# A gated cross-attention block with eight experts: the last routing table in units of 64 rows

## The chip, the cores and the metric

One core of a Trainium2 chip runs the whole kernel. The time is the device time of one execution in microseconds (us). TensorE is called PE, its weight loads PEld; VectorE is DVE, ScalarE is ACT, GpSimd is POOL, and SP is the engine that issues most of the DMAs. An engine that has to wait is released by a semaphore.

## The reference, cut to what matters

The first half computes, for each of 2 x 1024 tokens and each of 77 context rows, a score from a tanh over 256 features (`h`), and from the softmax of the scores a gate for the token. The second half is a mixture of eight experts of which each token uses two.

```python
h = jnp.tanh(txt_proj[:, None, :, :] + feat_proj[:, :, None, :] + b)   # 1024 x 77 x 256 for each of 2
rho = jnp.einsum('bftd,d->bft', h, w[:, 0])                            # masked, softmax, two gates
x = x + jnp.tanh(g_xattn[0]) * (w_s * features + b_s)
...
logits = jnp.einsum('bsd,ed->bse', x, router_w)                        # 8 experts, top 2
for eid in range(8):
    w = jnp.sum(jnp.where(idx == eid, vals, 0), axis=-1)
    h = jax.nn.gelu(x_flat @ w1[eid].T, approximate=False)             # 256 -> 1024
    out = out + w[:, None] * (h @ w2[eid].T)                           # 1024 -> 256
```

Everything is computed in fp32.

## The kernel before, in words

The 2048 tokens are taken in four quarters of 512. A quarter's tanh is cut into 40 blocks (`NBLK`), each with four context rows and half of the features. For a block DVE writes sums of token and context features into one of eight slots of `hbuf` (`sum_block`, line 975), POOL adds one of the four sums in blocks 1 to 6 of the quarters 1 to 3 (line 571), ACT takes the tanh of the sums in one instruction (line 663), and PE multiplies by the score weights (line 773). The table `OWN` says how many of a block's four sums ACT makes by itself, as the bias of a tanh of 512 columns (line 669); DVE then leaves those out. For line 773 the four context rows of a block go to four column groups of 32 of the PE array, and each reads another 512 columns of `hbuf`.

When a quarter's scores are complete, a chain of small steps (`settle`) computes gates, the router, and where each token's row goes in a scratch in DRAM that is sorted by expert. It runs on DVE between the sums of the next quarter, at the block numbers of `DVE_S`, and begins with `scores_out` (line 994) at block 3, which waits for PE's last product of the quarter. POOL scatters the rows (line 586). `ranks` and `table` then fill a routing table: an entry names the first row of a tile and its expert. Tables 0 to 2 have 5, 6 and 8 entries, which can be filled whatever the routing is. The last table takes all that is left, in whole tiles of 128 rows of one expert; `worst_case` gives 21 entries, so that there are 40 tiles (`NT`).

A tile i goes through these steps:

- SP loads the tile's rows (`xs_load`, line 449) into one of four places, and the expert's `w1`, 1 MB (`w1_load`, line 462), into one of two places, or for the tiles 16 to 18 into slots of `hbuf` that the tanh no longer uses. All eight `w2` lie in SBUF.
- The rows are turned, by PE for the first 20 tiles (line 796) and by 16 transposes of DVE (line 1145) from then on. `x_out` also takes the token numbers and the gates out of the rows (lines 1150 to 1154) and waits there for the addition of tile i-4.
- `up`: 16 matmuls, each with a 128x128 block of `w1` as weights and the 128 turned rows moving (line 812). The result is already turned, with the hidden units on the partitions. ACT takes the GELU (line 692).
- `down`: 8 matmuls with 128x128 blocks of that result as weights and 256 columns of `w2` moving (line 824).
- DVE scales by the gate (`y_out`, line 1161), after the addition of tile i-2 has ended.
- POOL adds the 128 rows to the output with an indirect DMA (`add`, line 596). An addition waits until the one before it has landed, as two tiles may hold the same token.

Tiles 0 to 18 are placed by hand among the tanh blocks (`UP`, `DOWN`, `GELU`, `XOUT` and so on). From tile 19 on, PE runs `up(i)` and then `down(i-1)`, a step for each tile; four steps stand in a loop that runs four times. In a step DVE runs `y_out(i-1)` and then `x_out(i+2)`.

Of the kernel before, what the change touches and what calls it, by code (L numbers as in the profile page):

```python
# [48 lines left out]

def worst_case():  # L50
# [13 lines left out]
    return SURE + max((2 * NTOK - P * SURE + w + E * (P - 1)) // P for w in lost)  # L64


NT = worst_case()
NT_LAST = NT - SURE
TABLES = TABLES + (NT_LAST,)

# [7 lines left out]
SPARE = 3  # L78


def in_register(eng, value):

    return value if isinstance(value, int) else eng.to_reg(value)
# [24 lines left out]
class Link:  # L108
# [5 lines left out]
    def __call__(self, ins, first=None):  # L114
# [5 lines left out]
        if first:  # L120
            value = in_register(self.eng, value)
            self.eng.wait_ge(*first)
# [3 lines left out]
def flamingo_moe(nc, x, ctxT, mask, columns, scalars, Ws, W, router, w1, w2, out):  # L126
    with ExitStack() as ctx:
# [59 lines left out]
        tokid = sb("tokid", [P, NTOK // P], I32)  # L187
        iota8 = sb("iota8", [P, E])
        iotan = sb("iotan", [P, NT_LAST])
# [3 lines left out]
        full = sb("full", [P, E])  # L193
        key = sb("key", [P, E])
# [10 lines left out]
        owns = sb("owns", [P, 2, NT_LAST, 2 * E])  # L205
        what = sb("what", [P, 2, NT_LAST, 2 * E])
        tabf = sb("tabf", [P, 2, NT_LAST])
        tab_e = sb("tab_e", [P, NT], I32)
        tab_r = sb("tab_r", [P, NT], I32)
        tab_o = sb("tab_o", [P, NT, E])  # L210
# [14 lines left out]
        xn = rows[:, :, 0:D]  # L225
        scratch = nc.dram_tensor("row_scratch", [NROWS, ROW], F32, kind="Internal").ap()
# [65 lines left out]
        w1_in = [sem("w1_in0"), sem("w1_in1")]  # L292
        spare_in = [sem("spare_in" + str(n)) for n in range(SPARE)]
# [10 lines left out]
        POOL_CONSTS = 11  # L304
# [67 lines left out]
        for name, places in (("x", XOUT), ("y", YOUT)):  # L372
            for i, g in enumerate(places):
# [8 lines left out]
        GPSIMD_SUMS = (1, 2, 3, 4, 5, 6)  # L382
# [6 lines left out]
        def by_gpsimd(q, k):  # L389

            return q > 0 and k in GPSIMD_SUMS

        WARM = 12
        QUADS = (NT - 1 - (SURE + 1)) // 4
        LOOP_END = SURE + 1 + 4 * QUADS
# [4 lines left out]
        def w1_at(i):  # L400

            if isinstance(i, int) and SURE - SPARE <= i < SURE:
                return hbuf[:, i - SURE + SPARE].rearrange("p (c u) m -> p c (u m)", c=DC)
            return w1_st[:, i % 2]

        @block.sync
        def _(sp):
# [37 lines left out]
            def xs_load(i, slot4):  # L445
                if not (isinstance(i, int) and i < 4):
                    sp.wait_ge(meta_ok, 2 * i - 6)
# [796 lines left out]
```

## Time and profile before

| | |
|---|---|
| median of 3 runs | 551.93 us (551.43 to 552.13) |
| the profiled execution | 550.95 us, span 549.0 us |
| PE busy | 501.2 us (91%) |
| DVE, ACT, POOL busy | 406.3, 354.7, 170.8 us |
| last `up` + `down` pair begins, span ends | about 530 and 549 us |

A busy time is the time in which an engine had at least one instruction in work. The chain of waits goes back from the last instruction, at each step to what released it. In a list of groups, the numbers behind the bar are the busy time, the mean duration of one instruction in ns, and the idle time before it with what ended it. A line of code is given as L824. Each fp32 matmul has two records, except for a PE transpose, which has one.

### The profile page before, as it was taken

How to read it: one execution, taken by the hardware profiler on the slowest of the kernel's cores; microseconds unless marked ns; L12 is line 12 of the kernel's file. 1: busy time of each engine (PE TensorE's matmuls, PEld its weight loads, DVE VectorE, ACT ScalarE, POOL GpSimd, SP SyncE). 2: the span in 40 equal slices, each digit the busy share in tenths (PEclk: the TensorE clock that was granted, in tenths of full speed). 3: DMA queues.
4: the chain of work that ended last, by engine and by line, in shares of the span. 5: the costliest groups of instructions: out<-in, count | busy, mean ns of one | idle time of the engine just before them, and what ended most of it. 6: DMA issues, size and time to landing. Idle time of an engine off the chain costs nothing.

```text
span 549.0 us, 10419 instructions
## 1 busy us (share of the span) xinstructions
PE 501.2 (91%) x3392; PEld 330.0 (60%) x3393; DVE 406.3 (74%) x1441; ACT 354.7 (65%) x331; POOL 170.8 (31%) x114
## 2 busy tenths in 40 slices
PE   7898888567999888999999999999999999999993
PEld 6442222104454443555555555788999999999992
DVE  4999997899874898894698986583566666666630
ACT  1899999999999999999799998331111111111110
POOL 2000007060039171059257444054222222222222
PEclk9699999878999999999999999999999999999999
DMA  4104930046322046133374443838566666666541
GB/s 137 40 0 159 423 119 1 0 161 231 126 78 86 11 162 208 50 117 107 87 211 132 136 145 107 325 81 270 164 179 183 187 177 179 188 189 188 178 103 19
DMA packets 32832, 77.48 MB, mean 141 GB/s; under 512 B 4471, under 2 KB 25591, under 8 KB 26647
## 3 DMA queue, kind: packets, MB, share of 16 engines
q1 hardware_dynamic: 24848, 67.22, 35.0%
q0 software_dynamic: 7344, 9.72, 9.7%
q8 instruction: 23, 0.38, 0.3%
q14 instruction: 18, 0.15, 0.1%
q10 hardware_dynamic: 599, 0.02, 0.1%
HBM read 60.65 MB, written 16.29 MB: 140 GB/s over the span
## 4 chain that ended last, share of the span: by engine, by line
PE 55%; ACT 24%; POOL 6%; DVE 5%; issue 5%; DMA 3%; SPq 0%; POOLq 0%; DVEq 0%; ACTq 0%
PE h_ps L812 21%; PE y_bank L824 20%; ACT hbuf L663 18%; PE rho L773 10%; ACT hbuf L669 5%; POOL row_scratch L586 3%; POOL hbuf L571 2%; DMA out<-y_sb,meta 2%; DVE hbuf L975 1%; POOL out L596 1%; PE misc L753 1%; DMA w_st<-in_w 1%; PE h_ps L718 1%; PE xsT_bank L796 1%; ACT hgT L692 1%
## 5 line engine op out<-in xcount | busy, mean ns | idle before, releaser
L663 ACT ACTIVATE hbuf<-hbuf 128x2048 f32<-128x2048 f32 (+3 forms) x160 | 238.7, 1548 | 13.8 <-DVE hbuf L975 13.8
L975 DVE TENSOR_SCALAR hbuf<-featT,txtb 128x512 f32<-128x512 f32 x490 | 208.5, 493 | 0.4
L773 PE MATMUL rho<-hbuf,wpad 128*32 128x512 f32 x1232 | 165.5, 622 | 29.5 <-ACT hbuf L669 19.3
L596 POOL DMA_INDIRECT out<-y_sb,meta x40 | 95.8, 2394 | 232.8 <-DMA out<-y_sb,meta 124.6
L812 PEld LDWEIGHTS h_ps<-xsT,w_st 128*128 128x128 f32 x1184 | 139.2, 194 | 27.3 <-issue 23.9
L824 PE MATMUL y_bank<-w_sb,hgT 128*128 x640 | 149.2, 383 | 1.8 <-DVE y_sb L1161 1.7
L812 PE MATMUL h_ps<-xsT,w_st 128*128 128x128 f32 x1184 | 144.4, 279 | 4.0 <-DMA w_st<-in_w 1.4
L692 ACT ACTIVATE hgT<-h_ps 128x1024 f32<-128x1024 f32 x40 | 40.8, 1019 | 148.7 <-PE h_ps L812 148.7
L824 PEld LDWEIGHTS y_bank<-w_sb,hgT 128*128 128x128 f32 x640 | 117.3, 190 | 31.3 <-issue 17.6
L773 PEld LDWEIGHTS rho<-hbuf,wpad 128*32 128x32 f32 x1232 | 30.5, 110 | 116.6 <-ACT hbuf L669 44.5
L1145 DVE STREAM_TRANSPOSE xsT<-xs 32x64 f32<-32x64 f32 x320 | 75.3, 235 | 4.1
L669 ACT ACTIVATE hbuf<-featT,txtb 128x512 f32<-128x512 f32 x108 | 71.8, 710 | 0.0
L1161 DVE TENSOR_SCALAR y_sb<-y_bank,meta 128x256 f32<-128x256 f32 x40 | 19.3, 482 | 64.2 <-PE y_bank L824 60.1
L586 POOL DMA_INDIRECT row_scratch<-rows,slot x32 | 34.4, 1074 | 32.3 <-DVE slot L1083 23.8
L571 POOL TENSOR_SCALAR hbuf<-featT,txtb 128x512 f32<-128x512 f32 x18 | 30.3, 2091 | 18.5 <-DVE featT L967 18.5
L1139 DVE COPY xsT<-xsT_bank 128x256 f32<-128x256 f32 x20 | 8.4, 422 | 22.4 <-PE xsT_bank L796 22.4
L562 POOL TENSOR_TENSOR rstd<-var,negh 128x4 f32<-128x4 f32 x4 | 4.6, 1160 | 58.4 <-DVE var L947 58.4
L753 PE MATMUL misc<-hgT,W_sb 128*128 128x512 f32 x32 | 15.6, 614 | 0.8 <-DVE hgT L963 0.8
L576 POOL TENSOR_TENSOR rstd<-var,negh 128x4 f32<-128x4 f32 x4 | 4.2, 1040 | 30.2 <-DVE var L1024 30.2
L994 DVE TENSOR_SCALAR tmp<-rho,mcol 128x512 f32<-128x512 f32 x4 | 3.0, 751 | 13.2 <-PE rho L773 13.2
L753 PEld LDWEIGHTS misc<-hgT,W_sb 128*128 128x128 f32 x32 | 5.5, 189 | 10.3 <-issue 8.2
L812 PEld LDWEIGHTS h_ps<-xsT,hbuf 128*128 128x128 f32 x96 | 11.3, 192 | 0.2
(135 smaller groups left out, 222.7 us busy)
## 6 DMA issues: line engine op xcount, KB each, us to landing
w_st<-in_w SPq DMA_DIRECT2D x37, 1024.0 KB, 4.9
w_sb<-in_w SPq DMA_DIRECT2D x8, 1024.0 KB, 14.1
xs<-row_scratch SPq DMA_DIRECT2D x40, 132.5 KB, 4.5
row_scratch<-pad SPq DMA_DIRECT2D x33, 132.5 KB, 21.2
hbuf<-in_w SPq DMA_DIRECT2D x3, 1024.0 KB, 7.6
x_res<-in_x SPq DMA_DIRECT2D x4, 512.0 KB, 5.9
out<-x_res SPq DMA_DIRECT2D x4, 512.0 KB, 5.0
hgT<-in_x SPq DMA_DIRECT2D x3, 512.0 KB, 3.7
```

The source lines that it names most:

```text
L571: g.tensor_scalar(hbuf[:, k % HB, j, :], featT[:, c, q, :], txtb[:, c, q // 2, CG * r + j:CG * r + j + 1], None, ALU.add).then_inc(pool_su ...
L586: g.indirect_dma_start(out=scratch, out_offset=bass.IndirectOffsetOnAxis(ap=slot[:, k, t:t + 1], axis=0), in_=rows[:, t, :], in_offset=Non ...
L596: g.indirect_dma_start(out=out, out_offset=bass.IndirectOffsetOnAxis(ap=meta[:, slot4, 0:1].bitcast(I32), axis=0), in_=y_sb[:, slot4 % 2, ...
L663: ins = s.activation(h, h, ACT.Tanh)
L669: ins = s.activation(hbuf[:, k % HB, j, :], featT[:, c, q, :], ACT.Tanh, bias=txtb[:, c, bb, CG * r + j:CG * r + j + 1])
L692: s.activation(hgT[:, par].rearrange("p c k -> p (c k)"), h_ps[:], ACT.Gelu).then_inc(hg_ok, 1)
L753: ins = t.matmul(misc[e][:], W_sb[:, c, e * P:(e + 1) * P], xnT[:, c, :], start=(c == 0), stop=(c == DC - 1))
L773: ins = t.matmul(rho[q % 2][32 * j:32 * j + 32, :], wpad[:, c, 31 - r:63 - r], hbuf[:, k % HB, j, :], start=(k == 0), stop=(last and c == ...
L812: ins = t.matmul(h_ps[:, k * P:(k + 1) * P], at[:, c, k * P:(k + 1) * P], xsT[:, par, c, :], start=(c == 0), stop=(c == DC - 1))
L824: ins = t.matmul(y_ps, hgT[:, par, c, :], w2_sb[:, bass.ds(e, 1), c, :], start=(c == 0), stop=(c == HC - 1))
L975: ins = v.tensor_scalar(hbuf[:, k % HB, j:j + 1, :], featT[:, c, q:q + 1, :], txtb[:, c, bb, CG * r + j:CG * r + j + 1], None, ALU.add)
L1145: ins = v.transpose(xsT[d:d + SQ, slot4 % 2, :, b:b + SQ], xs[b:b + SQ, slot4, 0:D].rearrange("p (c k) -> p c k", c=DC)[:, :, d:d + SQ])
```

## The change

The last table is counted in pieces of 64 rows. `worst_case` is computed with pieces, and gives 18 tiles in place of 21: 14 whole ones as before, and 4 mixed ones (`MIX`: tiles 24, 27, 30, 33) whose two halves of 64 rows may belong to two experts. There are 37 tiles.

A mixed tile needs two `w1` and a second `w2`, each loaded into a slot of `hbuf`. Its `up` has the rows as weights (128x64) and 512 columns of `w1` moving, each half in a column group of 64 of the PE array, 8 matmuls in all; the result has the rows on the partitions. After GELU PE turns it with 8 transposes into the two score banks, DVE copies it from there in two copies, and `down` takes 64 columns of it as weights for each half, 16 matmuls of 256 columns. POOL adds a mixed tile with two indirect DMAs, one after the other: the first 64 rows, and then all 128 with the first half's row numbers pointing behind the output.

ACT's own sums (`OWN`) fall from 28 to 20 in each of the quarters 1 to 3, and DVE makes those 8. The loops are written out, `up` and `down` have one form for all tiles, and PE reads an expert's number right before `down` in place of before the block or the `up` ahead of it. SP's order is changed around the new loads.

```diff
+PIECE = 64
+PIECES = P // PIECE
...
-    return SURE + max((2 * NTOK - P * SURE + w + E * (P - 1)) // P for w in lost)
+    pieces = max((2 * NTOK - P * SURE + w + E * (PIECE - 1)) // PIECE for w in lost)
+    return -(-pieces // PIECES)
+NLAST = worst_case()
+MIXED = E * (PIECES - 1) // PIECES
+WHOLE = NLAST - MIXED
+SPOTS = WHOLE + PIECES * MIXED
+NT = SURE + NLAST
+MIX = tuple(SURE + 5 + 3 * n for n in range(MIXED))
+def kept_in(s, n):
+    return (SPARE + 3 * s + n) % HB
...
         OWN = tuple(tuple(map(int, q)) for q in ("3332201001001001001001001001001001001001",
-               "3222222333111100000000000000000000000000",
-               "3222222333111100000000000000000000000000",
-               "3222222333111100000000000000000000000000"))
+               "1002222331111100000000000000000000000000",
+               "1002222331111100000000000000000000000000",
+               "3000222331111100000000000000000000000000"))
...
+            def mixed_weights(*which):
+                for m in which:
+                    for n in range(PIECES):
+                        at = entry(MIX[m]) + n
+                        e = sp.value_load(tab_e[0:1, at:at + 1], min_val=0, max_val=E - 1)
+                        free(kept_in(m, n), m)
+                        sp.dma_start(w1_all[:, kept_in(m, n)], w1[:, bass.ds(e, 1)].rearrange(
+                            "p o c m -> p (o c) m")).then_inc(mixed_in[m], 16)
+                    free(kept_in(m, PIECES), m)
+                    sp.dma_start(w2_all[:, kept_in(m, PIECES)], w2[:, bass.ds(e, 1)].rearrange(
+                        "p o c d -> p (o c) d")).then_inc(mixed_in[m], 16)
+            def free(slot, m):
+                before_it = [k for k in range(m) for n in range(3) if kept_in(k, n) == slot]
+                if before_it:
+                    sp.wait_ge(y_ps_ok, MIX[before_it[-1]] + 1)
...
+            rows_of(22)
+            mixed_weights(0)
+            weights_of(21)
+            rows_of(23)
+            weights_of(22)
+            rows_of(24)
+            weights_of(23)
+            mixed_weights(1)
+            rows_of(25, 26)
+            weights_of(25)
+            rows_of(27)
+            weights_of(26)
+            mixed_weights(2)
...
+                if mixed(i):
+                    m = MIX.index(i)
+                    pool.wait_ge(added, adds_to(i - 1) + 16)
+                    g.indirect_dma_start(
+                        out=out, out_offset=bass.IndirectOffsetOnAxis(ap=late_id[:, m:m + 1], axis=0),
+                        in_=y_sb[:, slot4 % 2, :], in_offset=None, compute_op=ALU.add).then_inc(added, 16)
...
+            def up_mixed(i):
+                pe.wait_ge(xsT_ok, i + 1)
+                pe.wait_ge(mixed_in[MIX.index(i)], 16 * (PIECES + 1))
+                pe.wait_ge(hg_ok, i)
+                for m in range(H // QT):
+                    for c in range(DC):
+                        for n in range(PIECES):
+                            at = slice(n * PIECE, (n + 1) * PIECE)
+                            ins = t.matmul(h_ps[at, m * QT:(m + 1) * QT], xsT[:, i % 2, c, at],
+                                           w1_all[:, kept_in(MIX.index(i), n), c, m * QT:(m + 1) * QT],
+                                           start=(c == 0), stop=(c == DC - 1), skip_group_check=True)
+                ins.then_inc(h_ps_ok, 1)
+            def turn_mixed(i):
+                pe.wait_ge(hg_ok, i + 1)
+                for k in range(HC):
+                    ins = t.transpose(rho[k // 4][:, k % 4 * P:(k % 4 + 1) * P], h_rows[:, k * P:(k + 1) * P], ident[:])
+                    if k % 4 == 3:
+                        ins.then_inc(turned_ps_ok, 1)
+            def down_mixed(i):
+                expert(i)
+                pe.wait_ge(turned_ok, 2 * (MIX.index(i) + 1))
+                pe.wait_ge(y_ok, i)
+                for c in range(HC):
+                    t.matmul(y_ps[0:PIECE, :], hgT[:, i % 2, c, 0:PIECE], w2_sb[:, bass.ds(experts[i], 1), c, :],
+                             start=(c == 0), stop=(c == HC - 1), skip_group_check=True)
+                    ins = t.matmul(y_ps[PIECE:P, :], hgT[:, i % 2, c, PIECE:P],
+                                   w2_all[:, kept_in(MIX.index(i), PIECES), c, :],
+                                   start=(c == 0), stop=(c == HC - 1), skip_group_check=True)
+                ins.then_inc(y_ps_ok, 1)
...
+            for i in range(SURE, NT):
+                first_part(i)
+                second_part(i - 1)
+                if mixed(i):
+                    turn_mixed(i)
+            second_part(NT - 1)
...
+            def mixed_out(i):
+                for m in range(2):
+                    dve.wait_ge(turned_ps_ok, 2 * MIX.index(i) + m + 1)
+                    v.tensor_copy(hgT[:, i % 2, HC // 2 * m:HC // 2 * (m + 1), :].rearrange("p c k -> p (c k)"),
+                                  rho[m][:]).then_inc(turned_ok, 1)
...
+            for i in range(SURE, NT):
                 y_out(i - 1, (i - 1) % 4)
+                if mixed(i):
+                    mixed_out(i)
                 if i < NT - 2:
+                    x_out(i + 2)
```

## Rows read from the trace of the kernel before

**Rows 1.** The page's 40 slices: busy tenths of PE and of the DMA engines, and GB/s

```profile
PE   7898888567999888999999999999999999999993
...
DMA  4104930046322046133374443838566666666541
GB/s 137 40 0 159 423 119 1 0 161 231 126 78 86 11 162 208 50 117 107 87 211 132 136 145 107 325 81 270 164 179 183 187 177 179 188 189 188 178 103 19
```

**Rows 2.** Stretches: length, busy PE, PEld, DVE, ACT, POOL, then granted clock, DMA share, GB/s

```profile
200.00:300.00 100.00, 94.14 (x682) 51.07 (x682) 82.32 (x276) 96.23 (x90) 45.44 (x24) 1.00 0.45 133
...
401.03:408.06 7.03, 7.03 (x50) 6.62 (x49) 4.36 (x19) 1.02 (x1) 1.80 (x2) 1.00 0.62 189
```

**Rows 3.** Chain of waits in order of time: start, length, engine, tile, line, records

```profile
302.85 1.00 PE rho L773 x8
...
305.77 2.71 PE rho L773 x24
...
314.11 1.92 PE y_bank L824 x8
...
403.33 3.57 PE h_ps L812 x32
406.90 3.46 PE y_bank L824 x16
```

**Rows 4.** Timeline of PE: start, length, line, operation, in brackets idle time before it

```profile
349.78 0.60 PE L781 MATMUL misc<-ident,tmp 128*128 128x128 f32 x4
...
377.02 0.38 PE L796 MATMUL xsT_bank<-ident,xs 128*128 128x128 f32 x2
```

**Rows 5.** Timeline of DVE in one step

```profile
403.61 0.48 DVE L1161 TENSOR_SCALAR y_sb<-y_bank,meta 128x256 f32<-128x256 f32 x1 [2.43 <-PE y_bank L824]
404.01 3.97 DVE L1145 STREAM_TRANSPOSE xsT<-xs 32x64 f32<-32x64 f32 x16
```

**Rows 6.** Groups of instructions by form

```profile
L663 ACT ACTIVATE hbuf<-hbuf 128x2048 f32<-128x2048 f32 x94 | 171.7, 1901 | 3.2 <-DVE hbuf L975 3.2
L663 ACT ACTIVATE hbuf<-hbuf 128x1536 f32<-128x1536 f32 x23 | 33.9, 1472 | 0.0
L975 DVE TENSOR_SCALAR hbuf<-featT,txtb 128x512 f32<-128x512 f32 x490 | 208.5, 493 | 0.4
L967 DVE COPY featT<-misc 128x512 f32<-128x512 f32 x8 | 5.5, 692 | 1.4 <-PE misc L753 1.3
L994 DVE TENSOR_SCALAR tmp<-rho,mcol 128x512 f32<-128x512 f32 x4 | 3.0, 751 | 13.2 <-PE rho L773 13.2
L824 PEld LDWEIGHTS y_bank<-w_sb,hgT 128*128 128x128 f32 x640 | 117.3, 190 | 31.3 <-issue 17.6
```

**Rows 7.** Timeline of POOL: additions, with the idle time before each

```profile
383.21 1.57 POOL L596 DMA_INDIRECT out<-y_sb,meta  x1 [5.34 <-DMA out<-y_sb,meta]
...
394.13 1.55 POOL L596 DMA_INDIRECT out<-y_sb,meta  x1 [3.09 <-DMA out<-y_sb,meta]
...
407.64 1.55 POOL L596 DMA_INDIRECT out<-y_sb,meta  x1 [5.23 <-DMA out<-y_sb,meta]
...
531.40 1.55 POOL L596 DMA_INDIRECT out<-y_sb,meta  x1 [2.85 <-DMA out<-y_sb,meta]
```

**Rows 8.** Timeline of SP: issue of DMAs

```profile
375.89 4.08 SPq L462 DMA_DIRECT2D w_st<-in_w  x2
...
408.21 0.33 SPq L462 DMA_DIRECT2D w_st<-in_w  x1
```

**Rows 9.** Timeline of ACT at the start of two quarters

```profile
109.22 0.63 ACT L663 ACTIVATE hbuf<-hbuf 128x512 f32<-128x512 f32 x1 [0.62 <-DVE hbuf L975]
...
171.49 1.94 ACT L669 ACTIVATE hbuf<-featT,txtb 128x512 f32<-128x512 f32 x3
173.33 1.05 ACT L663 ACTIVATE hbuf<-hbuf 128x1024 f32<-128x1024 f32 x1
```

**Rows 10.** Timeline of DVE at the start of quarter 2

```profile
173.96 0.75 DVE L994 TENSOR_SCALAR tmp<-rho,mcol 128x512 f32<-128x512 f32 x1 [1.61 <-PE rho L773]
```

More of the change, by code:

```diff
@@ L63, in worst_case, with mixed, entry, adds_to @@
         lost = after
-    return SURE + max((2 * NTOK - P * SURE + w + E * (P - 1)) // P for w in lost)
-NT = worst_case()
-NT_LAST = NT - SURE
-TABLES = TABLES + (NT_LAST,)
+    pieces = max((2 * NTOK - P * SURE + w + E * (PIECE - 1)) // PIECE for w in lost)
[5 more added lines that the diff above has]
+NT = SURE + NLAST
+TABLES = TABLES + (SPOTS,)
+NTAB = SURE + SPOTS
+SPARE = 3
+MIX = tuple(SURE + 5 + 3 * n for n in range(MIXED))
+def mixed(i):
+    return i in MIX
+def entry(i):
+    if mixed(i):
+        return SURE + WHOLE + PIECES * MIX.index(i)
+    return i - sum(j < i for j in MIX)
+def adds_to(i):
+    return 16 * (1 + sum(PIECES if mixed(j) else 1 for j in range(i + 1)))
+def kept_in(s, n):
+    return (SPARE + 3 * s + n) % HB
+def home(i):
+    return 2 + i - SURE + SPARE if SURE - SPARE <= i < SURE else i % 2
+def same_home(i):
+    return [j for j in range(i) if not mixed(j) and home(j) == home(i)]
+def landed(i):
+    return sum(16 * (PIECES if mixed(j) else 1) for j in range(i % 4, i + 1, 4))
 CAP = NTOK + P
@@ L387, in summed, with pooled, pooled_until @@
             return n, n - min(OWN[q][k], n - 1)
-        def by_gpsimd(q, k):
-            return q > 0 and k in GPSIMD_SUMS
+        def pooled(q, k):
+            return BY_GPSIMD[q][k]
+        def pooled_until(g):
+            return sum(sum(quarter) for quarter in BY_GPSIMD[:g // NBLK]) + sum(BY_GPSIMD[g // NBLK][:g % NBLK + 1])
         WARM = 12
-        QUADS = (NT - 1 - (SURE + 1)) // 4
-        LOOP_END = SURE + 1 + 4 * QUADS
         SQ = 32
@@ L464, in rows_of @@
             def rows_of(*tiles):
                 for i in tiles:
-                    xs_load(i, i % 4)
+                    if i >= 4:
+                        sp.wait_ge(meta_ok, 2 * i - 6)
+                    for n in range(PIECES if mixed(i) else 1):
+                        at = slice(n * PIECE, (n + 1) * PIECE) if mixed(i) else slice(0, P)
+                        r = sp.value_load(tab_r[0:1, entry(i) + n:entry(i) + n + 1], min_val=0, max_val=NROWS - P)
+                        sp.dma_start(xs[at, i % 4, :], scratch[bass.ds(r, at.stop - at.start), :]).then_inc(
+                            xs_in[i % 4], 16)
@@ L604, in _ @@
             add(0, 0)
-            sums(2)
+            sums(81, 82, 83, 84, 85, 86)
             add(1, 1)
@@ L689, in gelu @@
                 act.wait_ge(h_ps_ok, i + 1)
-                if not (isinstance(i, int) and i < 2):
+                if mixed(i):
+                    s.activation(h_rows, h_ps[:], ACT.Gelu).then_inc(hg_ok, 1)
+                    return
+                if i >= 2:
                     act.wait_ge(y_ps_ok, i - 1)
@@ L881, in _ @@
                 block_of(min(g // NBLK, NQ), g - NBLK * min(g // NBLK, NQ))
[L882 to L890 removed]
+            for i in range(SURE, NT):
+                first_part(i)
+                second_part(i - 1)
+                if mixed(i):
+                    turn_mixed(i)
+            second_part(NT - 1)
         @block.vector
```

326 lines of the change are left out of this document (175 added, 151 removed).

## The prediction, made before the changed kernel ran

> **What bounds the kernel now.** I read the slices first: PE is at 9 tenths and more in almost every slice, and in the last third, where the tiles of the last table run, the DMA engines are at 6 [rows 1]. The stretches say what that means: between 200 and 300 us ACT is busy 96.23 of 100 and PE 94.14, so ACT's tanh sets the pace there with PE close behind; in one step of the last table PE is busy 7.03 of 7.03 us at granted clock 1.00 (2.4 GHz), the others far less [rows 2]. The chain of waits then shows the price of a step: an `up` of 3.57 and a `down` of 3.46 follow one another with nothing between, 7.03 us a tile [rows 3]. There are 21 such tiles, 147.6 us, so a tile taken away is worth 7.03 us as long as PE stays the one that ends last.
>
> **The change part by part.**
>
> *Three tiles fewer.* 3 x 7.03 = 21.1 us go.
>
> *Four tiles become mixed.* The trace has no matmul in column groups of 64, but it has groups of 32: a block of `rho` is four matmuls of 512 columns. One block takes 1.00 us in the chain, three take 2.71 [rows 3], so a further block costs (2.71 - 1.00) / 2 = 0.855, and 0.145 is paid on entering. One `down` matmul of 256 columns over the whole array takes 3.46 / 8 = 0.43, so a single matmul of 512 takes about 0.86: the four groups run at once, in the time of one. I take it that two groups of 64 do too. Then `up` of a mixed tile is four pairs of 512 columns, 4 x 0.855 = 3.42, and `down` eight pairs of 256, 8 x 0.43 = 3.46. A half `down` after `rho` takes 1.92 where half of 3.46 is 1.73 [rows 3], so leaving narrow groups costs 0.19 and a visit 0.145 + 0.19 = 0.335; a mixed tile makes two visits, 0.67. The turn is eight transposes: four took 0.60 and two 0.38 [rows 4], so 0.11 each and 0.88 in all. The sum is 3.42 + 3.46 + 0.67 + 0.88 = 8.43, or 1.40 over a whole tile, and 5.6 us for four. The ends: if the halves ran one after the other, 8 x 0.855 + 16 x 0.43 + 0.88 + 0.67 = 15.3, which is 33 us more for four; if visits and turn cost nothing, 6.88, which is 0.6 us less. I take 8.43, as the block of `rho` is the same kind of instruction.
>
> *What hides behind it, and what is late next.* GELU of a mixed tile has the 3.46 us of `down(i-1)` ahead of the turn. On DVE, `y_out` and 16 transposes end at 404.01 + 3.97 = 407.98 [rows 5], and the `up` that needs them begins 7.03 after the one at 403.33, at 410.36: 2.4 us of room. `mixed_out` puts two copies of 692 ns [rows 6] ahead of the transposes, and they wait some 0.6 for the turn to end, 2.0 us in all, while the turn moves PE's need back by 0.88. So 1.3 us of room stay, and this costs nothing; if it were gone, each of four tiles would pay what is missing.
>
> *One more addition for each mixed tile.* Additions run one after the other. Alone one takes 3.09 + 1.55 = 4.64 or 2.85 + 1.55 = 4.40 us; beside a load of `w1` it takes 5.23 + 1.55 = 6.78 [rows 7]. The queue behind a late addition is `x_out` and `y_out` on DVE, and PE waits for these. Before, the last table had one addition for each 7.03 us. Now 14 x 7.03 + 4 x 8.43 = 132.1 us hold 22 of them, 6.0 each. And there is more traffic to meet: 1 MB takes 1.049 / 423 GB/s = 2.5 us of all 16 engines at the rate of the fullest slice [rows 1]. A step's DMA share is 0.62 of 7.03, 4.36 us [rows 2]; three steps with a mixed tile among them have two loads more and half or one addition more, 3 x 4.36 + 5.0 + 0.9 = 19.0 of 22.5 us, a share of 0.84. If six in ten additions meet a load, they take 4.5 + 0.6 x 2.3 = 5.9 on average, and fit. I take nothing for it; the ends are nothing, and all 22 at 6.85, 150.7 us, 18.6 more than PE needs.
>
> What three loads in a row do to an addition is not in the trace. The addition before the one at 383.21 took 5.34 and some 1.57 more, 6.9 in all [rows 7], with two loads issued around its start [rows 8], hardly more than beside one. The Trainium skill, "DMA: Bandwidth & Descriptors", Queues, rings and completion order, has each DMA engine turn from one queue to the next after a packet, so that a second and third load would not be waited for. By this the price of a burst stays at 6.9; without it, an addition behind three loads would take up to 4.5 + 3 x 2.4 = 11.7, and four of these 19 us more. This leaves the sum and makes the rival below less likely.
>
> *SP's new order.* The second `w2` of the third mixed tile waits until `down` of tile 24 has ended, and the rows of tile 28 stand behind it. They are needed about one step later and have at most two loads of 2.5 us ahead of them, so I take nothing, with up to 2 us for each of the last two mixed tiles as the other end.
>
> *ACT's own sums.* Three of them take (173.33 - 171.49) / 3 = 0.61 us each [rows 9]; widening the joint tanh by 512 columns costs 1901 - 1472 = 429 ns [rows 6]. Eight fewer in each of three quarters save 24 x 0.18 = 4.4 us of ACT. DVE gets eight sums of 208.5 / 490 = 0.43 more, 3.4 us a quarter. Six of them (four in quarter 3) stand ahead of L994, where DVE waits for PE: 13.2 us in four times [rows 6], the shortest 1.61 [rows 10]. So 2.6 us are mostly hidden, with 0.9 uncovered in quarter 2. The last two stand at block 9, where ACT already waits for DVE, 0.62 us [rows 9]: 0.85 late in each quarter. Faster ACT work ahead of it brings the `settle` chain forward by about as much. The ends are 4.4 us saved and 3 x 0.85 + 0.9 = 3.5 lost; I take 0.8 saved, as the row at 109.22 says that DVE sets the pace just there.
>
> *The rest.* PE's read of the expert number now stands right before `down`. PE's weight loads of `down` stood idle for 17.6 us in 40 tiles with nothing to wait for [rows 6], 0.44 each; twice that in the nine `down` of the stretch where PE is the bound would be 4 us, nothing where the queue ahead of it is full. I take nothing. The written-out loops gain nothing, as the steps had no gap, and the larger table is one entry more.
>
> **The sum.** -21.1 + 5.6 - 0.8 = -16.3 against the profiled execution's 550.95, hence 534.6; the median of the runs is 0.98 above that execution, so I expect 535.6.
>
> **The rivals.**
>
> *A: the additions become the chain.* For it: 6.0 us each is all there is, one beside a load takes 6.78, and the share of DMA rises. Against: before, they caught up within one addition once a load was missing (4.40 at 531.40). With eight in ten meeting a load they take 6.4, 141 us in place of 132: -16.3 + 8.7 = -7.6, about 544.
>
> *B: the halves of a mixed tile do not run at once.* The place is PE in tiles 24, 27, 30 and 33. A mixed tile of more than 7.03 + 21.9 / 4 = 12.5 us turns the gain into a loss; one after the other it takes 15.3, which gives -21.9 + 33 = +11, about 563. For it: nothing of this width is in the trace. Against: four groups of 32 run at once.
>
> *C: the weight loads come to stand alone.* Loads of a mixed tile, 16 and 32 records, would not run under the matmuls of the other half: 48 loads of 6.62 / 49 = 0.135 us [rows 2] are 6.5 us a tile and 26 in all, for some 562. Against: in the same row the loads fill 6.62 us beside 7.03 of matmul that use the same rows of the array. The Trainium skill, "TensorE: Matmul & The Clock Gate", Part 3, says that a weight load runs under a matmul only where the row group differs. Both halves use all rows, so by that C would hold; the trace speaks against it.
>
> *D: the change of `OWN` pays in full,* and DVE is hidden: 3.6 us more, 532.
>
> *E: the last table is not the end.* If ACT's part loses 3.5 us and SP's order 4, 544; this is near A and counted with it.
>
> **How the numbers follow.** My forecast, 532 to 540, has 0.69; A and E 0.16, between 540 and 547; D down to 530 0.06; B 0.03, C 0.02; all additions beside loads (18.6 - 16.3, some 554) 0.02; an outcome within 0.2% 0.02. The range that holds 8 in 10 goes from 530.5 to 546, the forecast's own from 532 to 540. About 0.2% is what a measurement of this kernel can tell from no change. Faster has 0.91, the same 0.02, slower 0.07.
>
> **What would show it.** A mixed step in the chain of waits of 8.4 us, with `up` near 3.5, `down` near 3.6 and a turn near 0.9; PE busy in all of the last table without idle time before L824's and L812's successors; additions of 4.4 to 7 us and none later than two steps; quarters 1 and 2 shorter by a few tenths each. It is wrong if mixed steps are over 10 us, if `y_out` waits for an addition and PE for `y_out`, or if the first 345 us change by more than 3.

## The result, and the profile after

The changed kernel takes 543.72 us in the median of five runs (539.94 to 545.2), the kernel before 551.84 on the same chip (550.46 to 552.13). The ratio is 0.9856, with a 95% interval of 0.9823 to 0.9888. So the change gains 8.1 us, half of the 16.3 that were forecast. The time lies inside the range, but where rival A was priced (about 544), not in the forecast's own 532 to 540.

The profiled execution is the shortest of the five: 539.94 us, span 538.2. The other four are 3.7 to 5.3 us longer, with a mean granted clock of 0.967 to 0.971 where this one had 0.974, and they have no trace; so what follows accounts for the best case. The page's slices of PE and DMA after the change, to be held against [rows 1]:

```profile
PE   7897879668999988999989999999799999799992
...
DMA  4104930046323047133376344736988979565512
GB/s 140 41 0 163 426 126 1 1 161 236 129 79 88 12 163 214 42 129 99 99 201 158 125 142 118 273 93 220 348 268 293 301 231 330 136 185 149 148 21 28
```

Where the DMA engines stood at an even 6 in the last third, they now swing between 9 and 5, and PE is no longer at 9 throughout. The chain that ended last, by engine and then by line:

```profile
ACT 34%; DMA 27%; PE 21%; issue 7%; DVE 5%; POOL 5%; POOLq 0%; DVEq 0%; ACTq 0%
ACT hbuf L767 28%; DMA out<-y_sb,meta 22%; PE rho L876 8%; PE h_ps L918 6%; ACT hbuf L773 5%; DMA out<-y_sb,late_id 5%; PE y_bank L930 5%; POOL row_scratch L683 2%; POOL hbuf L668 1%; POOL out L693 1%; PE h_ps L821 1%; ACT hgT L799 1%; PE misc L856 1%; DVE rows L1172 1%; DVE hbuf L1109 1%
```

In the kernel before, PE held 55% of this chain and the additions' DMAs 2%. Now PE holds 21%, and the two kinds of addition (`meta`: every tile's; `late_id`: a mixed tile's second) hold 27%. From 372 us to the end the chain goes from one addition to the next; the time from one's issue to the next one's is called a link below. TensorE's own work came out as computed. PE's timeline around mixed tile 24 (columns as in [rows 4]):

```profile
422.42 3.65 PE L944 MATMUL h_ps<-hbuf,xsT 128*64 128x512 f32 x16
426.00 3.72 PE L930 MATMUL y_bank<-w_sb,hgT 128*128 x16
429.56 1.04 PE L952 MATMUL rho<-ident,featT 128*128 128x128 f32 x8
430.43 3.74 PE L918 MATMUL h_ps<-xsT,w_st 128*128 128x128 f32 x32
...
437.70 3.84 PE L918 MATMUL h_ps<-xsT,w_st 128*128 128x128 f32 x32
441.38 3.62 PE L930 MATMUL y_bank<-w_sb,hgT 128*128 x16
444.93 3.65 PE L944 MATMUL h_ps<-hbuf,xsT 128*64 128x512 f32 x16
```

From one mixed `up` to the next there is one mixed tile and two whole ones: 444.93 - 422.42 = 22.51 us, where three whole tiles take 21.09 [rows 3]. A mixed tile costs 1.42 us more than a whole one. The tanh phase, in the chain of waits, the kernel before and then the changed one:

```profile
340.48 5.41 PE rho L773 x36
```

```profile
336.17 5.42 PE rho L876 x36
```

The last stage of `rho` begins 4.3 us earlier. What was lost again shows as idle time of PE (in brackets):

```profile
381.63 1.99 PE L930 MATMUL y_bank<-w_sb,hgT 128*128 x8 [3.25 <-DVE y_sb L1334]
...
460.11 0.42 PE L961 MATMUL y_bank<-w_sb,hgT 128*64 x1 [3.43 <-DVE hgT L1326]
...
524.05 3.72 PE L930 MATMUL y_bank<-w_sb,hgT 128*128 x16 [0.80 <-DVE y_sb L1334]
```

DVE was itself waiting both times, for an addition:

```profile
380.47 0.21 DVE L1314 TENSOR_SCALAR meta<-xs,limit 128x1 int32<-128x1 f32 x1 [6.87 <-DMA out<-y_sb,meta]
...
457.85 0.21 DVE L1314 TENSOR_SCALAR meta<-xs,limit 128x1 int32<-128x1 f32 x1 [8.44 <-DMA out<-y_sb,late_id]
```

These additions on POOL's timeline (as [rows 7]: in brackets the wait for the addition before), and the loads that SP issued around them (as [rows 8]):

```profile
372.26 1.60 POOL L693 DMA_INDIRECT out<-y_sb,meta  x1 [0.30 <-issue]
381.24 1.56 POOL L693 DMA_INDIRECT out<-y_sb,meta  x1 [7.37 <-DMA out<-y_sb,meta]
...
448.63 1.55 POOL L699 DMA_INDIRECT out<-y_sb,late_id  x1 [2.58 <-DMA out<-y_sb,meta]
458.61 1.55 POOL L693 DMA_INDIRECT out<-y_sb,meta  x1 [8.43 <-DMA out<-y_sb,late_id]
...
531.46 1.55 POOL L693 DMA_INDIRECT out<-y_sb,meta  x1 [3.00 <-DMA out<-y_sb,meta]
```

```profile
372.48 1.48 SPq L518 DMA_DIRECT2D w_st<-in_w  x2
375.10 2.54 SPq L508 DMA_DIRECT2D xs<-row_scratch  x3
377.69 0.44 SPq L488 DMA_DIRECT2D out<-x_res  x1
...
446.35 0.34 SPq L518 DMA_DIRECT2D w_st<-in_w  x1
447.64 1.43 SPq L528 DMA_DIRECT2D hbuf<-in_w  x2
```

The first addition behind the scatters is issued at 372.26, with the loads of tiles 19 and 20 beside it; the next waits 7.37 us for it. In the kernel before it waited 5.34 [rows 7]. The second addition of tile 24 begins at 448.63, with three loads issued from 446.35 on (a burst); the next is issued 9.98 us later. `x_out` waits for it on DVE, `mixed_out` of tile 27 stands behind `x_out`, and PE behind that. At the end, 14.15 us lie between the start of the last `down` and the end of the span, 2.8 more than the 11.4 before, mostly since the last addition is issued 7.4 us after that start in place of 5.1.

The account of the profiled execution: -21.1 (three tiles) + 5.7 (four mixed ones at 1.42) - 4.3 (tanh phase) + 2.3 (the stall at 381, where before there was one of 0.9) + 3.4 (the stall at 460) + 2.8 (the end) = -11.2. Measured is 539.94 - 550.95 = -11.0.

### The profile page after: what moved, and what is told of

Same layout as the page of the kernel before. It is cut to its first block, busy times and chain, and to the rows that moved or that the text cites. A ratio compares the mean times of both kernels' runs of the same rounds, so it can differ in the third digit from the quotient of the medians.

```text
span 538.2 us, 9878 instructions
## 1 busy us (share of the span) xinstructions
PE 483.3 (90%) x3280; PEld 297.3 (55%) x3280; DVE 413.9 (77%) x1419; ACT 347.3 (65%) x304; POOL 169.2 (31%) x119
## 4 chain that ended last, share of the span: by engine, by line
ACT 34%; DMA 27%; PE 21%; issue 7%; DVE 5%; POOL 5%; POOLq 0%; DVEq 0%; ACTq 0%
ACT hbuf L767 28%; DMA out<-y_sb,meta 22%; PE rho L876 8%; PE h_ps L918 6%; ACT hbuf L773 5%; DMA out<-y_sb,late_id 5%; PE y_bank L930 5%; POOL row_scratch L683 2%; POOL hbuf L668 1%; POOL out L693 1%; PE h_ps L821 1%; ACT hgT L799 1%; PE misc L856 1%; DVE rows L1172 1%; DVE hbuf L1109 1%
## 5 line engine op out<-in xcount | busy, mean ns | idle before, releaser
L767 ACT ACTIVATE hbuf<-hbuf 128x2048 f32<-128x2048 f32 (+3 forms) x160 | 248.6, 1612 | 14.8 <-DVE hbuf L1109 14.8
L1109 DVE TENSOR_SCALAR hbuf<-featT,txtb 128x512 f32<-128x512 f32 x514 | 221.5, 495 | 0.4
L693 POOL DMA_INDIRECT out<-y_sb,meta x37 | 84.8, 2292 | 220.8 <-DVE y_sb L1334 103.8
L930 PE MATMUL y_bank<-w_sb,hgT 128*128 x528 | 124.3, 384 | 4.2 <-DVE y_sb L1334 4.1
L918 PEld LDWEIGHTS h_ps<-xsT,w_st 128*128 128x128 f32 x960 | 110.8, 192 | 29.3 <-issue 22.2
L918 PE MATMUL h_ps<-xsT,w_st 128*128 128x128 f32 x960 | 117.1, 278 | 5.1 <-DVE xsT L1303 2.4
L930 PEld LDWEIGHTS y_bank<-w_sb,hgT 128*128 128x128 f32 x528 | 96.6, 190 | 34.4 <-issue 23.2
L1309 DVE STREAM_TRANSPOSE xsT<-xs 32x64 f32<-32x64 f32 x272 | 64.1, 236 | 3.5
L773 ACT ACTIVATE hbuf<-featT,txtb 128x512 f32<-128x512 f32 x84 | 56.3, 708 | 0.0
L961 PE MATMUL y_bank<-w_sb,hgT 128*64 x64 | 14.7, 382 | 3.4 <-DVE hgT L1326 3.4
L963 PE MATMUL y_bank<-hbuf,hgT 128*64 128x256 f32 x64 | 14.7, 382 | 0.0
```

The costliest lines, as they stand in the source:

```text
L693: g.indirect_dma_start(out=out, out_offset=bass.IndirectOffsetOnAxis(ap=meta[at, slot4, 0:1].bitcast(I32), axis=0), in_=y_sb[at, slot4 % 2 ...
L767: ins = s.activation(h, h, ACT.Tanh)
L773: ins = s.activation(hbuf[:, k % HB, j, :], featT[:, c, q, :], ACT.Tanh, bias=txtb[:, c, bb, CG * r + j:CG * r + j + 1])
L918: ins = t.matmul(h_ps[:, at], w1_at(i)[:, c, at], xsT[:, i % 2, c, :], start=(c == 0), stop=(c == DC - 1))
L930: ins = t.matmul(y_ps, hgT[:, i % 2, c, :], w2_sb[:, bass.ds(experts[i], 1), c, :], start=(c == 0), stop=(c == HC - 1))
L1109: ins = v.tensor_scalar(hbuf[:, k % HB, j:j + 1, :], featT[:, c, q:q + 1, :], txtb[:, c, bb, CG * r + j:CG * r + j + 1], None, ALU.add)
```

## The experiments

Eighteen kernels ran, each beside the kernel before, whose medians were 550.1 to 551.2. "Neither" means without the mixed tiles' loads and second additions.

| kernel | us, median | ratio to before, 95% |
|---|---|---|
| the changed kernel | 543.72 | 0.9856 (0.9823 to 0.9888) |
| no second additions | 536.97 | 0.9743 (0.9722 to 0.9763) |
| no loads for mixed tiles | 538.57 | 0.9781 (0.9764 to 0.9797) |
| neither | 537.43 | 0.9754 (0.9736 to 0.9773) |
| neither, tile 20's weights moved back | 533.0 | 0.9696 (0.9681 to 0.9711) |
| before, 2 KB packets | 550.46 | 0.9995 (0.9967 to 1.0023) |
| changed, 2 KB packets | 537.48 | 0.9748 (0.9702 to 0.9794) |
| changed, 1 KB packets | 536.43 | 0.9734 (0.9684 to 0.9783) |
| changed, 1 KB packets, tile 20's weights moved back | 534.43 | 0.9728 (0.9706 to 0.9751) |
| before, new table of ScalarE's additions | 547.25 | 0.9947 (0.9926 to 0.9967) |
| changed, old table | 547.2 | 0.9935 (0.9912 to 0.9957) |

**Take the suspects away: second additions, loads, both.** The first kernel:

```diff
-                if mixed(i):
-                    m = MIX.index(i)
-                    pool.wait_ge(added, adds_to(i - 1) + 16)
-                    g.indirect_dma_start(
-                        out=out, out_offset=bass.IndirectOffsetOnAxis(ap=late_id[:, m:m + 1], axis=0),
-                        in_=y_sb[:, slot4 % 2, :], in_offset=None, compute_op=ALU.add).then_inc(added, 16)
```

> The changed kernel without the second addition of the four mixed tiles; the later half of their rows is never added to the output. Theory: the chain of additions (22 in the tail at 6 us and more with their issue) is what the end waits for in the changed kernel; with 18 of them left they take less than the 131.4 us of TensorE's 14 x 7.03 + 4 x 8.25, TensorE is the bound again and the time falls to 535 to 537. Rival (the loads alone): the bursts of three 1 MB loads stretch the additions that stand, and 541 to 544 stays. Rival (noise and the earlier stage): 543 stays and the chain of waits still shows additions from 372 on.

The second empties `mixed_weights` and drops the wait for it ahead of `up_mixed`.

> The changed kernel without the twelve 1 MB loads for the mixed tiles (their matmuls read what the buffers hold, so the four mixed tiles compute on other weights). Theory: both the four second additions and the 12 MB make the chain late; without the loads no addition takes over 7 us with its wait, 14 x 6.9 + 8 x 4.6 = 133.4 us stand against TensorE's 131.4, and the time is 534 to 537. Rival (the second additions alone): 541 to 544 stays, since 22 additions are still there.

> The changed kernel without the twelve loads and without the four second additions (four mixed tiles on other weights, later halves not added). Theory: TensorE alone bounds the tail: 14 whole tiles at 7.03 and 4 mixed at 8.25 us, then the tail's last steps, 387.2 + 131.4 + 12.1 = 530.7 and 1.7 around the span: 531 to 534, within 3 us of either of the two taken away alone, because each alone is enough to bring the chain under TensorE. Rival (mixed tiles cost more on TensorE than their records show, or the earlier stage loses it): 540 or more.

537.0, 538.6 and 537.4: each alone brings back 5 to 7 us, both together no more. So it is a threshold: with either suspect gone, the additions keep up with PE. POOL's waits after 385 us, without second additions:

```profile
POOL out L693 <- DMA out<-y_sb,meta: 67.8, 13, 8.5
POOL out L693 <- DVE y_sb L1328: 38.3, 7, 6.5
```

POOL waits seven times for DVE, which it did not do once in the changed kernel. Their PE shows no stall at 460, and 46 to 50% of the chain is PE's. But all three come out 3 to 5 us above the 531 to 534 that the third one's expectation named; PE still stalls 3.5 to 4.1 us, until 382 to 384, in each, and then works for some us at a lower granted clock, as shown below.

**What the stall at 381 is.** The first try put tile 20's weights behind x1's store and the rows of tile 22, and spread the first mixed tile's three loads:

```diff
-            weights_of(19, 20)
+            weights_of(19)
             settled(3)
...
             rows_of(22)
-            mixed_weights(0)
+            weights_of(20)
+            mixed_part(0, 0)
             weights_of(21)
...
+            mixed_part(0, 1)
             weights_of(22)
...
+            mixed_part(0, 2)
```

> The changed kernel with SP's order alone changed: the weights of tile 20 behind the store of x1 and the rows of tile 22 (in the changed kernel they are issued beside the first addition of the tail, at 372.5), and the three loads of the first mixed tile one by one behind the weights of tiles 20, 21 and 22 in place of all three at once. Theory: the addition that takes 9 us there (372.26 to 381.24) falls to the 6.9 of the kernel before, TensorE's stall of 3.2 us at 381.6 goes, and one of four bursts goes: 538 to 541. Rival (the stall is set by the additions queued up behind the scatter, not by the loads): 543 to 544 stays.

543.36 (0.9775 to 0.9897): no gain that shows. The first addition did fall, to a wait of 5.52 us, but tile 24's is issued at 450.95 where it was at 444.61, behind links of 9.2, 9.8 and 10.3 us: the spread loads met additions of their own. As two edits stand in one kernel, it can't tell what tile 20's load is worth. The clean form puts tile 20's load alone back where the kernel before has it:

```diff
-            weights_of(19, 20)
+            weights_of(19)
             settled(3)
+            weights_of(20)
```

> Without the twelve loads and the four second additions, as in the earlier run of 537.4 (four mixed tiles on other weights, later halves not added), and tile 20's weights issued behind the wait for the scatters, where the kernel before has them, in place of ahead of it. Theory: ahead of it they meet the first addition behind the scatters, whose landing is waited for 7.4 to 7.9 us in every run that has them there and 5.3 to 5.8 in every run that has not; so the stall of TensorE of 3.5 us before tile 17's or 18's down falls to 1.5 and the time to 535 to 536. Rival (the stall comes from the earlier end of the tanh phase alone): 537 to 538 and an addition of 7 us stays.

533.0 against 537.4, and the intervals of the ratios don't touch: 3 to 4 us hang on this one load. POOL's and PE's rows there:

```profile
372.97 1.60 POOL L685 DMA_INDIRECT out<-y_sb,meta  x1 [0.30 <-issue]
380.08 1.56 POOL L685 DMA_INDIRECT out<-y_sb,meta  x1 [5.50 <-DMA out<-y_sb,meta]
```

```profile
380.48 1.99 PE L916 MATMUL y_bank<-w_sb,hgT 128*128 x8 [1.38 <-DVE y_sb L1319]
```

5.50 us in place of 7.66 without the edit, and a stall of 1.38 in place of 3.52. The stall cost more than its length. These are PE's next two groups without the edit:

```profile
384.01 2.50 PE L915 MATMUL y_bank<-w_sb,hgT 128*128 x8 [3.52 <-DVE y_sb L1318]
386.31 3.12 PE L903 MATMUL h_ps<-xsT,hbuf 128*128 128x128 f32 x16
```

With the edit they take 1.99 and 1.95 us. Without it TensorE's granted clock was 0.67 on average from 384 to 388 us and 0.90 from 388 to 392, as it stood at its lower level of 0.50 (1.2 GHz) for part of that time; with the edit it stayed at 1.00. From the stall's end to `up` of tile 19 this makes 7.20 us in place of 5.56. So of the 3.8 us by which the tails of the two profiled executions differ, 2.1 are the shorter stall and 1.6 the clock. The edit in the changed kernel itself:

> The changed kernel with tile 20's weights behind the wait for the scatters, where the kernel before has them; nothing else. Theory: the first addition behind the scatters is waited for 5.5 us in place of 7.4, TensorE's stall of 3.2 us before tile 17's down falls to 1 to 1.5, and as every later link of the chain hangs on that addition, the time falls by 2 to 4.4 us: 539.5 to 542 against 543.7. Rival (what is gained at 381 us is waited for at the bursts, since the chain has no slack and loads there come sooner too): 543 to 544.5, as with the earlier run whose order put tile 20's weights still later and spread the first burst (543.4).

540.86, with runs from 539.57 to 547.62 and a ratio of 0.9856 (0.9813 to 0.9899), the changed kernel's own: inconclusive. The stall at 381 fell to 1.66, the one at 460 stood at 4.3, and behind it the granted clock was 0.50 from 460 to 464 us, which cost another 2.8.

**What an addition pays beside a load.** The loads of weights cut into transfers with shorter rows; bytes and places stay:

```diff
-                    sp.dma_start(w1_at(i), w1[:, bass.ds(e, 1)].rearrange("p o c m -> p (o c) m")).then_inc(
-                        w1_in[home(i)], 16)
+                    for u in range(PARTS):
+                        at = slice(u * H // PARTS, (u + 1) * H // PARTS)
+                        sp.dma_start(w1_at(i)[:, :, at], w1[:, bass.ds(e, 1), :, at].rearrange(
+                            "p o c m -> p (o c) m")).then_inc(w1_in[home(i)], 16)
...
```

> The changed kernel with each 1 MB load of weights cut so that its packets are 2 KB in place of 8 KB (two transfers by halves of the columns for w1, four by rows for w2); same bytes, same places in SP's order. Theory: an addition's packets (1 KB) take turns with a load's packets on the same DMA engines, so what a load adds to an addition goes by the size of the load's packets; the 5.3 us of an addition beside a load fall toward the 3.0 us of one alone, the bursts too, 22 additions then take 22 x (1.55 + 4) = 122 us against TensorE's 131, and the time is 535 to 538. Rival (what the additions lose is bandwidth, bytes for bytes): no change, 542 to 545. Rival (smaller packets make the loads themselves late): slower than 545, with stalls of TensorE on weights.

> The kernel before with its w1 loads in packets of 2 KB. Theory: there the additions (6.9 us) just keep under TensorE's 7.03 a tile and TensorE is the bound, so shorter additions change little: 549 to 551, and the halves keep a gain of 12 to 14 us over it once both kernels have 2 KB packets. Rival (the packets gain on their own, whatever the tiles): 545 or less.

> The changed kernel with the weights in packets of 1 KB in place of 2 KB (four transfers for a w1, eight for a w2). Theory: a turn of a load's packet halves once more, additions lose less than behind 2 KB packets, TensorE is the bound: 535 to 537. Rival (small packets move fewer bytes per time or cost SP's issue, so the loads land late): 538 to 543, and additions as long as with 2 KB.

537.48 changed, 550.46 before, 536.43 with 1 KB. In the kernel before the effect can be read by itself, since nothing else moves. Transfers issued from 395 to 525 us (KB each, median us from issue to landing) and POOL's waits from 385 us (total, times, longest), before and then with 2 KB packets:

```profile
w_st<-in_w SPq DMA_DIRECT2D x18, 1024.0 KB, 4.9
...
out<-y_sb,meta POOLq DMA_INDIRECT x19, 6.2
...
POOL out L596 <- DMA out<-y_sb,meta: 108.0, 21, 6.5
POOL out L596 <- DVE y_sb L1161: 8.2, 2, 5.2
```

```profile
w_st<-in_w SPq DMA_DIRECT2D x38, 512.0 KB, 4.1
...
out<-y_sb,meta POOLq DMA_INDIRECT x20, 3.7
...
POOL out L601 <- DVE y_sb L1166: 90.8, 17, 5.5
POOL out L601 <- DMA out<-y_sb,meta: 31.1, 7, 5.6
```

The same bytes in smaller packets and transfers, and an addition lands in 3.7 us in place of 6.2. POOL now waits for DVE 17 times in place of 2. The time doesn't move, since PE was the bound there already. In the changed kernel, where it was not, the same edit is worth 6 us. But there a typical addition did not get cheaper, as the theory had it: the median from issue to landing was 4.0 us with 8 KB packets, 4.7 with 2 KB and 5.0 with 1 KB. What went are the long links: of the 26 from tile 14's addition on, six took over 8 us, then three, then one. The rival by bytes falls; with 2 KB packets in both kernels the change gains 13.0 us. Packets and transfers were cut together, so which of the two sizes does it isn't shown.

The rival by late loads holds for one tile. With 1 KB packets PE stands before `up` of tile 21:

```profile
406.26 3.81 PE L925 MATMUL h_ps<-xsT,w_st 128*128 128x128 f32 x32 [2.33 <-issue]
```

The four transfers of that tile's `w1`, which SP issues behind the 16 for the first mixed tile, went out from 398.86 on, and the last landed at about 406.2.

The Trainium skill, "DMA: Bandwidth & Descriptors", Bandwidth, advises transfers of 1 MiB and more, for 75% of the peak rate and more. By that the cut would have cost bandwidth; here the kernels with transfers of 512 and 256 KB are the faster ones, as the long links and not the rate of the loads held PE up.

**Shorter or earlier additions.** Second additions over 64 rows; tile 14's addition in the middle of the scatters (POOL's order); then mixtures.

```diff
-                        out=out, out_offset=bass.IndirectOffsetOnAxis(ap=late_id[:, m:m + 1], axis=0),
-                        in_=y_sb[:, slot4 % 2, :], in_offset=None, compute_op=ALU.add).then_inc(added, 16)
+                        out=out, out_offset=bass.IndirectOffsetOnAxis(ap=late_id[0:PIECE, m:m + 1], axis=0),
+                        in_=y_sb[PIECE:P, slot4 % 2, :], in_offset=None, compute_op=ALU.add).then_inc(added, 16)
...
```

> The changed kernel with the second addition of a mixed tile over the 64 rows of the later half alone, in place of all 128 rows (64 of which go to spare rows). Theory: a second addition costs by the rows that it moves; the four together were worth 6.7 us (543.7 against 537.0 without them), and half of that comes back: 540 to 541. Rival (the four cost by being four more links, with issue, flight and landing, not by their rows): 543 to 544 stays.

```diff
                 for t in range(TPQ):
+                    if q == 3 and t == 2:
+                        add(14, 2)
                     for k in range(2):
...
             scatter(3)
-            add(14, 2)
```

> The changed kernel with one addition (tile 14's) issued by POOL in the middle of the last eight scatters, in place of behind them; weights in 8 KB packets as in the changed kernel. Theory: this addition, issued at 372.3 and landed at about 380, is what the stall of TensorE at 381.6 waits for (3.2 us in the profiled execution of the changed kernel, 3.1 to 4.1 in the runs without loads or second additions), and the chain of additions starts one link too late: with it early, the stall goes and all later additions come some 5 us sooner, 536 to 540. Rival (the scatters and the store of x1 set the start of the tail, not that addition): 542 to 545 stays, with the first tile of the tail late by the 1.6 us of its issue.

544.21 for the halved rows (0.982 to 0.9911) and 540.98 for the early addition (0.9784 to 0.9907). Neither can be told from the changed kernel. The second additions did land sooner, in 4.7 us in place of 6.4, and the stall at 381 did fall to 0.9 with the early addition. But another of 1.8 came at 401, where tile 21's `w1` landed 11.0 us after its issue, and PE's stall at 460 stood at 3.5 and 4.2, with the granted clock down to 0.50 behind it in both. In these two runs what one link gave was waited for at the next burst.

> The changed kernel with all three: second additions of 64 rows, weights in packets of 2 KB, the new order of SP. Theory: the chain of additions falls behind TensorE, which then bounds the tail as with neither loads nor second additions (537.4), and the stall at 381 that stood there too goes: 532 to 535. Rival (the three remedy one and the same wait, and the stall at 381 stays): 537, no better than the best of the three alone.

> Weights in packets of 2 KB and tile 14's addition in the middle of the scatters. Theory: the two remedies act on different terms (the price of an addition beside loads; the first link's start), so TensorE bounds from 381 on: 532 to 535. Rival: they remedy the same wait, 537 as with the packets alone.

> The changed kernel with weights in packets of 1 KB, second additions of 64 rows and tile 14's addition in the middle of the scatters. Theory: all three shorten the chain of additions, TensorE bounds from 390 on: 533 to 536. Rival (with 1 KB packets TensorE is the bound already and the other two are hidden): 536 to 537.5.

539.14, 536.48 and 537.3: with small packets the rest brings nothing that the runs can tell. The first of these has the spread loads too, and PE's wait of 3.9 for `mixed_out` again.

> The changed kernel with the weights in packets of 1 KB, and tile 20's weights behind the wait for the scatters. Theory: two terms remedied, the bursts and the first addition: 534 to 536 against 536.4 with the packets alone. Rival (1 KB packets have already cut that addition to 5.0): 536 to 537.5.

534.43, with a ratio of 0.9728 (0.9706 to 0.9751). Against 1 KB packets alone (0.9734) the second edit isn't shown. Its median is the lowest of the kernels that leave nothing out, about 15 us under the kernel before and 9 under the changed one.

**The table of ScalarE's additions,** on the kernel before, undone in the changed kernel, and undone beside 2 KB packets:

```diff
-               "3222222333111100000000000000000000000000",
+               "1002222331111100000000000000000000000000",
...
```

> The kernel before with the new table of ScalarE's own additions alone (no halves, no mixed tiles). Theory: this part pays in full in the tanh phase, since the last stage of that phase starts 4.3 us earlier in the changed kernel (336.17 against 340.48 in the chain of waits), and the tail of 21 whole tiles, which is bound by TensorE there, passes it on: 4 us faster than before, near 547.5. Rival 1 (the prediction's term): 0.8 us, near 551. Rival 2: the addition chain keeps its own pace in the tail and swallows it: no change at the end although the tail starts 4 us earlier.

> The changed kernel with the old table of ScalarE's own additions (the rest of the change stays: halves, mixed tiles, SP's order). Theory: the table alone was worth 3.5 us on the kernel before (547.25 against 550.75), and the tanh phase ends later by as much here; the additions behind the scatters wait for that phase, so the whole chain moves with it: 546 to 548 against the changed kernel's 543.7. Rival (once the additions are the chain, an earlier end of the tanh phase is swallowed by them): 543 to 544.5 as with the new table.

> The changed kernel with weights in packets of 2 KB and the old table of ScalarE's own additions. Theory: what is left is the change of the tiles without the table and with shorter additions; the table is worth 3 to 4 us here too: 540 to 542 against 537.5 with the new table, so that halves and packets alone are worth 9 to 11 us over the kernel before. Rival (the additions swallow the table's gain): 537 to 538.

547.25, 547.2 and 541.18 (0.9728 to 0.9856). By the ratios the table is worth 0.53% or 2.9 us (1.8 to 4.1) alone, 0.8% or 4.3 us in the changed kernel (with the old table the granted clock fell to 0.50 behind both of PE's stalls, 1.5 us each), and 0.4% or 2.4 us beside small packets, where the intervals overlap. The chain of additions doesn't swallow it: the scatters, and with them the first link, move with the end of the tanh phase. So the tiles alone, without the table, gained 0.65%, 3.6 us, where 15.5 were forecast.

## Why the prediction was wrong, step by step

**TensorE's terms held.** A mixed tile costs 1.42 us more than a whole one, forecast 1.40: `up` with its entry 3.58, the turn 0.87, `down` 3.60, and 0.4 on the four whole halves beside them. The halves run at once, so B and C fall; `mixed_out` caused no stall where the additions were out of the way. With neither loads nor second additions and tile 20's load moved back, the terms -21.1 + 5.7 - 4.3 = -19.7 lead from 550.95 to 531.3, and that profiled execution took 532.62, with a stall of 1.38 left at 381.

**"I take nothing for it" was the step that failed.** It set 22 additions of 5.9 us against 132 us of PE. The mean was near: 26 links from 372.26 to 531.46 are 6.1 each, and the last table's own, from 405.60 on, 6.0. Three things were wrong.

The first is the count. Tile 14's addition is the first to go out behind the scatters, five tiles ahead of the last table, and so 27 additions stood before the end, not 22. The row of it was there: the addition before the one at 383.21 [rows 7] belongs to tile 14, while PE was at tile 17. The second is the use of a mean. `y_out` waits for the addition two tiles back and `x_out` for the one four back, so one addition of 10 us stalls PE though the mean would fit, and no short one pays that back. In the profiled execution the chain cost 2.3 + 3.4 + 2.8 = 8.5 us. The third is the price of a stall. In ten of the eighteen kernels the profiled execution shows the granted clock at 0.50 for some us behind a stall of 2.1 to 4.3 us in the tail, which cost 1.2 to 2.8 us beside the stall. The sum has no term for it. Whether it is what makes the four longer executions of the changed kernel longer isn't shown.

Two of the prediction's own signs of being wrong appeared: PE waited for `y_out`, which stood behind an addition, and the first 345 us changed by more than 3, namely by 4.3. Rival A named the right chain, and 0.16 was too little for it: the 18 links from 407.64 to 531.40 [rows 7] take 6.9 us each, so 7.03 - 6.9 = 0.13 us a tile was all the slack that the kernel before had. That its time, 544, came out is in part luck. It added 8.7 us by a mean of 6.4 a link, where the last table's links took 6.0, and took the table at 0.8; the loss was larger, 10 to 12, and so was the table's gain.

**The price of a burst was mis-sized.** 6.9 us was taken; beside a mixed tile's burst of loads the next addition was issued 8.5 to 10.3 us later, between that and the 11.7 that it named as the other end. The Trainium skill, "DMA: Bandwidth & Descriptors", Queues, rings and completion order, says that a DMA engine turns between queues a packet at a time. The kernel before fits that: 6.2 us became 3.7 when its loads were cut and nothing else. What doesn't follow is what the prediction drew from it, that a second and third load cost nothing more. That more of an addition's own packets meet a load's the longer loads keep coming would fit, but no run measured it by itself.

**SP's order was read in the wrong place.** "I take nothing" was argued for the loads of the last two mixed tiles. The load of tile 20, moved ahead of the wait for the scatters, was passed over: it meets the first link, which is waited for 7.2 to 8.2 us in place of 5.3 to 5.8 in every kernel that has it there and 8 KB packets (with small packets 5.0 to 6.1 in either place), and costs 3 to 4 us of time where the bursts are gone.

**The table was mis-sized:** 0.8 us forecast, 2.9 (1.8 to 4.1) alone, 4.3 in the profile. DVE's wait at [rows 9] was read as the pace of the whole stage. ACT's waits for DVE rose from 13.8 to 14.8 us in all, so most of D's 4.4 came.

**What stays open:** how the 10 to 12 us that the tiles' part lost divide between bursts, second additions and tile 20's load, since the first two act as a threshold and the third could not be told in the changed kernel itself. The profiled execution shows 8.5 us of them. Part of the rest may lie ahead of the tail: the addition before the last scatters is issued at 359.12 there, and at 359.6 to 361.2 in seven kernels whose code up to that point is the same.

## What to carry to other kernels

Before work is taken off the bound, look for the serial chain that runs just under it. Count its links from the moment its queue forms, not from the stage's first tile, and judge it by its longest link against the buffers' depth, not by its mean. After a stall, read the granted clock as well as the idle time. Where small transfers with a wait behind each share DMA engines with bulk loads, try the bulk loads in smaller packets first; here that was worth 6 us where the chain bounded and nothing where it didn't. Then look for the load that this makes late.

## What the runs showed of the hardware

Packets of 1 KB took more DMA time for the same bytes than packets of 8 KB in the changed kernel. Share of the 16 engines for SP's transfers from 395 to 525 us, 8 KB packets and then 1 KB (packets, MB, share):

```profile
q1 hardware_dynamic: 5044, 23.43, 50.2%
```

```profile
q1 hardware_dynamic: 27131, 25.80, 62.4%
```

That is 2.1% a MB and 2.4% a MB. Packets of 2 KB in the kernel before did not take more: 2.28% a MB with 8 KB and 2.26% with 2 KB. A transfer of 256 KB landed 3.7 us after its issue in the median, one of 1 MB after 5.2; but a whole `w1` in four transfers took about 6.4 from the first issue to the last landing.

A stall of TensorE can cost clock as well as time. In the kernel without loads and second additions the granted clock fell to 0.50 behind a stall of 3.52 us, and 24 records that take 3.94 us at 1.00 took 5.62.
